# A two-layer RWKV kernel: work moved between its state stage, its feed-forward stage and the head of the next tile

## The chip, the cores and the metric

One core of a Trainium2 chip runs the whole program. The metric is the device time in microseconds, here of three runs of the kernel before. Engine names below are those of the profile: PE is TensorE, PEld its weight load, DVE VectorE, ACT ScalarE, POOL GpSimd, SP SyncE.

## The reference

Two RWKV-6 layers in fp32 over x of shape (2, 512, 512), 32 heads of 16 channels. The second layer has the same form as the first:

```python
xa = ln(x); sx = shift(xa) - xa
xxx = tanh((xa + sx * maa_x) @ maa_w1)              # 5 groups of 32 columns
xw, xk, xv, xr, xg = xa + sx * (maa_f + xxx_f @ maa_w2_f)
w = exp(-exp(time_decay + tanh(xw @ decay_w1) @ decay_w2))
r, k, v = xr @ Wr.T, xk @ Wk.T, xv @ Wv.T; g = silu(xg @ Wg.T)
a = k_t[:, None] * v_t[None, :]                      # per head, for each token t
out_t = r_t @ (u * a + s);  s = a + w_t[:, None] * s
x = x + (groupnorm(out) * g) @ Wo.T
xc = ln(x); xk2, xr2 = xc + (shift(xc) - xc) * (fmaa_k, fmaa_r)
x = x + sigmoid(xr2 @ fWr.T) * (square(relu(xk2 @ fWk.T)) @ fWv.T)
```

The initial state and the initial shifted rows come from 18 rows of a second input.

## The kernel before, in words

The 512 tokens are cut into tiles of 128, so there are 4 tiles in each layer and 8 in all (`tile`, n = 0 to 7). Channels lie on the 128 partitions: 4 channel groups by 2 batches make C = 8 columns blocks of 128 tokens. Each engine has its own queue, written out by hand, and semaphores order them; every engine goes through its queue strictly in the order written, apart from what the profile shows of PE.

The recurrence is computed by doubling. Level i joins blocks of 2^i tokens. `scale_level` (L846, DVE) multiplies the right half of r (RB) and the left half of k (KB) by the decay of the neighbouring half and halves the decay tile WT; `copy_halves` (L360, ACT) copies the other halves. Below 16 tokens (levels 0 to 3, and the diagonal) the outputs are made pair by pair, in 17 chunks of 512 columns: POOL multiplies r and k (`products`, L249), PE sums over the 16 channels of a head with a matmul against HEAD into one of two PSUM banks EX (`sum_pairs`, L567), DVE multiplies the sum with v and reduces it (`use_pairs`, L871). The banks alternate, so sum c waits until DVE has read sum c - 2. The product buffers PR are three and from chunk 6 on five.

From 16 tokens on (levels 4, 5, 6, and level 7, which carries the state to the next tile) k and v are turned by PE into rows of tokens. There are 16 turns, `TURNS`, in the order of levels 4 (8 turns), 7 (2), 5 (4), 6 (2). For each turn four matmuls give k transposed times v (`kv_pair`, L582), DVE masks the result to the heads (L949, into ST), and four matmuls apply it to r (`apply_pair`, L600, into PO); level 7 updates STATE instead (L956, L958). `kv_pair` interleaves the matmuls of two turns, which at levels 4 and 5 read 32 rows each of two different row groups of the array; `apply_pair` interleaves two turns that write 32 columns each of two different column groups. L642 is the carry product, STATE applied to r; L674 adds the pair part OE to PO with an identity matmul and closes the state stage. `transposes` (L556) turns k for the next level.

The stages of a tile, in PE's order: the head (chunks 9 to 16 of the pairs, with `mix` W and `mix` K of the next tile's time mixing among them, L619 to L636), the state stage (L638 to L676, with `mix` V, R, G, `decay_hidden` and the key projection of the next tile among the turns), then the next tile's projections around the group norm and the output projection Wo, then the feed-forward stage or FFN (L704 to L735: Wfk, Wfr, Wfv, with chunks 0 to 8 of the next tile's pairs and `hidden` of the tile after). `mix` (L523) is eight matmul instructions with 32 rows; DVE scales each mix (`scale_mix`, L829), POOL adds xa (`add_mix`, L238). `fk_in`, `fr_in` mark the inputs of Wfk and Wfr (`toward`, L815). FGATE (L1040) is the last DVE step of the FFN, and POOL adds it to x (L295).

## Time and profile before

| | |
|---|---|
| median of 3 runs | 1159.13 us (1156.84 to 1160.5) |
| profiled execution, its own time | 1160.73 us |
| its span | 1158.9 us |
| TensorE clock, mean granted | 0.920 |
| PE, PEld | 1025.8 us (89%), 712.0 us (61%) |
| DVE, ACT, POOL | 688.2 us (59%), 306.8 us (26%), 297.5 us (26%) |

Busy time is the time in which an engine executes anything. Tiles begin their carry products (L642) at 128.60, 269.66, 403.93, 534.58, 667.92, 808.98, 943.26 and 1064.02 us, so that tiles of one and the same work take between 130.7 and 141.1 us. A granted clock of 1.00 is 2.4 GHz and 0.50 is 1.2 GHz. An fp32 matmul is two MATMUL instructions in the trace, a transpose is one.

### The profile page before, as it was taken

To read this page: it belongs to the slowest core of one execution; us is meant where nothing else is said; L and a number is where in the kernel's file an instruction comes from. 1 tells how busy PE (TensorE), PEld (TensorE's weight loads), DVE (VectorE), ACT (ScalarE), POOL (GpSimd) and SP (SyncE) were. 2 spreads that over 40 slices of the span, in tenths; PEclk is the share of its full clock that TensorE was granted. 3 is DMA by queue.
4 is the path that set the end of the run, shared out by engine and by line. 5 is a ranking of instruction groups with operands and counts; after the bars stand their busy time and mean duration, and the time that the engine had idled before them with its cause. 6 is when DMAs were issued, how large, how long until landed. Compare 5 with 4: busy or idle time off the path is not lost.

```text
span 1158.9 us, 13936 instructions
## 1 busy us (share of the span) xinstructions
PE 1025.8 (89%) x5232; PEld 712.0 (61%) x5232; DVE 688.2 (59%) x1135; ACT 306.8 (26%) x470; POOL 297.5 (26%) x196
## 2 busy tenths in 40 slices
PE   4977899998999799998999899998999989997747
PEld 2763586646775387745776377754877458764624
DVE  3248644856557863868458744667538685478440
ACT  1132104421233114322134212422143310541111
POOL 0334210542014420433114410234204241143000
PEclk9788699988999899998999879996999989999868
DMA  9100000000000003100012100000000000000000
GB/s 362 42 0 1 1 1 1 1 0 0 0 0 0 1 1 105 73 1 1 1 37 73 36 1 1 1 1 18 0 0 0 18 1 1 1 1 19 1 1 18
DMA packets 4768, 23.74 MB, mean 20 GB/s; under 512 B 560, under 2 KB 1200, under 8 KB 2544
## 3 DMA queue, kind: packets, MB, share of 16 engines
q1 hardware_dynamic: 4720, 23.08, 5.4%
q8 instruction: 32, 0.52, 0.2%
q14 instruction: 16, 0.13, 0.0%
HBM read 20.98 MB, written 2.10 MB: 20 GB/s over the span
## 4 chain that ended last, share of the span: by engine, by line
PE 59%; DVE 26%; issue 12%; ACT 2%; DVEq 0%; DMA 0%; POOLq 0%; POOL 0%; SPq 0%
PE PT L485 10%; PE PO L494 8%; PE EX L595 6%; PE PM L534 5%; PE EX L579 5%; PE PM L494 4%; PE PO L614 4%; DVE KB L867 3%; PE PM L485 3%; DVE QB L885 3%; PE PT L558 3%; DVE RD L894 2%; DVE MX L818 2%; DVE MX L840 2%; DVE RB L865 2%
## 5 line engine op out<-in xcount | busy, mean ns | idle before, releaser
L949 DVE TENSOR_TENSOR ST<-EX,CONST 128x512 f32<-128x512 f32 x128 | 83.0, 685 | 102.2 <-PE EX L595 101.9
L242 POOL TENSOR_TENSOR MX<-MX,XA 128x1024 f32<-128x1024 f32 x40 | 86.9, 2174 | 206.7 <-DVE MX L840 206.7
L270 POOL TENSOR_TENSOR PR<-RB,KB 128x512 f32<-128x512 f32 x80 | 110.2, 1391 | 113.7 <-DVE WT L869 63.0
L579 PE MATMUL EX<-PR,CONST 128*128 128x512 f32 x160 | 94.7, 688 | 39.0 <-DVE QB L885 25.8
L885 DVE TENSOR_TENSOR QB<-EX,VB 128x512 f32<-128x512 f32 x112 | 76.9, 687 | 63.4 <-PE EX L579 61.0
L264 POOL TENSOR_TENSOR PR<-RB,KB 128x512 f32<-128x512 f32 x16 | 23.3, 1474 | 306.2 <-ACT RB L354 306.2
L840 DVE SCALAR_TENSOR_TENSOR MX<-PM,VEC,SX 128x256 f32<-128x256 f32 x160 | 68.2, 478 | 48.9 <-PE PM L534 46.4
L579 PEld LDWEIGHTS EX<-PR,CONST 128*128 128x128 f32 x160 | 29.7, 211 | 77.9 <-issue 44.2
L534 PE MATMUL PM<-TH,MAA 32*128 32x256 f32 x256 | 73.3, 431 | 1.6 <-ACT THB L329 0.7
L894 DVE TENSOR_REDUCE RD<-QB 128x64 f32<-128x512 f32 (+2 forms) x104 | 71.3, 686 | 3.6
L614 PE MATMUL PO<-ST,RB 128*32 128x128 f32 (+1 forms) x896 | 69.8, 284 | 1.1 <-DVE ST L949 1.1
L579 PE MATMUL EX<-XM,CONST 128*128 128x512 f32 x80 | 53.9, 762 | 18.8 <-DVE QB L885 18.7
L865 DVE TENSOR_TENSOR RB<-RB,WT 128x512 f32<-128x512 f32 x56 | 52.7, 941 | 29.8 <-ACT RB L354 24.2
L485 PE MATMUL PT<-MX,Wv 128*128 128x256 f32 x256 | 62.4, 406 | 8.4 <-ACT KB L337 8.4
L595 PE MATMUL EX<-VT,SQ 32*128 32x128 f32 x768 | 65.3, 298 | 4.0 <-DVE ST L949 3.2
L534 PEld LDWEIGHTS PM<-TH,MAA 32*128 32x128 f32 x256 | 50.4, 207 | 25.3 <-issue 16.0
L485 PE MATMUL PO<-MX,Wfk 128*128 128x256 f32 x256 | 60.8, 394 | 4.2 <-DVE MX L818 4.2
L485 PE MATMUL PT<-MX,Wk 128*128 128x256 f32 x256 | 64.1, 396 | 0.0
L595 PEld LDWEIGHTS EX<-VT,SQ 32*128 32x128 f32 x768 | 54.8, 200 | 14.1 <-issue 9.5
L485 PEld LDWEIGHTS PT<-MX,Wv 128*128 128x128 f32 x256 | 51.5, 204 | 19.3 <-issue 6.9
L494 PE MATMUL PO<-Wo,XM 128*128 128x512 f32 x128 | 59.1, 616 | 3.3 <-DVE XM L985 3.3
L614 PEld LDWEIGHTS PO<-ST,RB 128*32 128x32 f32 (+1 forms) x896 | 53.9, 117 | 10.7 <-DVE ST L949 4.8
(116 smaller groups left out, 1723.7 us busy)
## 6 DMA issues: line engine op xcount, KB each, us to landing
Wk<-squares SPq DMA_DIRECT2D x2, 1024.0 KB, 7.6
Wv<-squares SPq DMA_DIRECT2D x2, 1024.0 KB, 7.4
Wr<-squares SPq DMA_DIRECT2D x2, 1024.0 KB, 8.5
Wg<-squares SPq DMA_DIRECT2D x2, 1024.0 KB, 9.5
Wo<-squares SPq DMA_DIRECT2D x2, 1024.0 KB, 11.8
Wfk<-squares SPq DMA_DIRECT2D x2, 1024.0 KB, 12.5
Wfr<-squares SPq DMA_DIRECT2D x2, 1024.0 KB, 13.3
Wfv<-squares SPq DMA_DIRECT2D x2, 1024.0 KB, 14.2
```

Source lines behind the costliest of these rows:

```text
L242: nc.gpsimd.tensor_tensor(mx[:, :, :, :], mx[:, :, :, :], XA[:, :, :, 1:T + 1], ALU.add).then_inc(s["mixed"], 1)
L270: nc.gpsimd.tensor_tensor(o[:, :].rearrange("p (k t s) -> p k t s", t=h, s=h), r.unsqueeze(3).broadcast_to(shape), k.unsqueeze(2).broadcas ...
L485: last = nc.tensor.matmul(out_ps[:, go * BT:(go + 1) * BT], w[:, gi, go * P:(go + 1) * P], rhs[:, gi * BT:(gi + 1) * BT], start=(gi == 0), ...
L494: last = nc.tensor.matmul(out_ps[:, b * E:(b + 1) * E], lhs[:, g * BT + b * T:g * BT + (b + 1) * T], w[:, g, :], start=(g == 0), stop=(g = ...
L534: last = nc.tensor.matmul(PM[:, g * BT:(g + 1) * BT], w2[:, g * P:(g + 1) * P], th, start=True, stop=True)
L579: last = nc.tensor.matmul(EX[c % 2][:, :], HEAD, PR[BUFFER[c]][:, :], start=True, stop=True)
L595: last = nc.tensor.matmul(EX[(NCH + t + d) % 2][:, j * P:(j + 1) * P], kt_rows(ORDER.index(i), c)[lo:lo + wide, :], VT[lo:lo + wide, c, :] ...
L614: last = nc.tensor.matmul(PO[lo:lo + wide, c * P:(c + 1) * P], RB[i % 4][:, c * T + lo:c * T + lo + wide], ST[(t + d) % NST][:, j, :], sta ...
L840: last = nc.vector.scalar_tensor_tensor(out=mx[:, g, :, :], in0=PM[:, g * BT:(g + 1) * BT].rearrange("p (b t) -> p b t", b=B), scalar=VEC[ ...
L885: nc.vector.tensor_tensor(out[:, :].rearrange("p (k t s) -> p k t s", t=h, s=h), EX[c % 2][:, :].rearrange("p (k t s) -> p k t s", t=h, s= ...
L894: chain(nc.vector.tensor_reduce(out=part[:, k0:k0 + nb, :], in_=QB[:, :].rearrange("p (k t s) -> p k t s", t=h, s=h), axis=AX.X, op=ALU.add))
L949: nc.vector.tensor_tensor(ST[t % NST][:, :, :], EX[(NCH + t) % 2][:, :].rearrange("p (c j) -> p c j", c=C // 2), hmask, ALU.mult).then_inc ...
```

## The change

In the head, `mix` W and `mix` K are gone, and three more of the pair chunks: EARLY goes from 9 to 12. They are issued in the FFN of the tile before: PE's order there is now Wfr, sums 5 and 6, Wfr, sum 7, `turn_v`, `hidden`, Wfv's first half, sums 8 and 9, `mix` W, Wfv's second half, sums 10 and 11, `mix` K. DVE's order in the FFN follows it: level 0's scaling comes after the input of Wfk instead of before the second layer norm's output is read, levels 2 and 3 come before the pairs 2 and 4, and the scaling of mix W and of mix K stand before pair 9 and behind pair 11. POOL makes 14 products ahead instead of 12, begins them only when DVE has normalised the rows, adds mix W and K behind product 16, and K only when level 6 is scaled. ACT copies the halves of levels 2 and 3 one step earlier.

In the state stage, the 8 turns of level 4 are ordered by half instead of by pairs of blocks: turns 0 to 3 are the four blocks of the first half, 4 to 7 those of the second. `state_products` interleaves the matmuls of four turns, of rows 0, 32, 64 and 96, into four banks (EX0, EX1 and both banks of PM); `apply` interleaves four turns that write columns 0, 32, 64 and 96. The first `state_products` comes ahead of the carry product, and the carry product stands between it and `apply`. Levels 5 and 7 and 6 keep pairs; their order on PE, and that of the mixes V, R, G and the key columns, is written out anew.

Cut to its core (empty lines, the removed `kv_pair`, `apply_pair` and turn loop, which are in the listing above, and the new semaphores are left out):

```diff
-VEC_FIRST, VEC_LAYER, VEC_TILE = 49, 12, 74
+VEC_FIRST, VEC_LAYER, VEC_TILE = 56, 12, 74
...
+        KV_BANKS = [EX[0][:, :], EX[1][:, :], PM[:, 0:BANK], PM[:, BANK:2 * BANK]]
...
-            for q in range(0, blocks, 2):
-                TURNS += [(i, q + d, h) for h in range(2) for d in range(min(2, blocks))]
+            step = min(blocks, 4)
+            TURNS += [(i, q, h) for h in range(2) for q in range(step)]
         NTURN = len(TURNS)
-        NPAIR = NTURN // 2
-        APPLIED = [sum(u[0] != LEVELS for u in TURNS[t % 2:t + 1:2]) for t in range(NTURN)]
-        NAPPLY = APPLIED[-1]
+        QUADS = 2 * (T // (2 << PAIR_LEVELS))
+        GROUP = [t % 4 if t < QUADS else t % 2 for t in range(NTURN)]
+        KV_COUNT = [GROUP[:t + 1].count(GROUP[t]) for t in range(NTURN)]
+        KV_TILE = [GROUP.count(r) for r in range(4)]
+        APPLY_GROUP = [GROUP[t] if TURNS[t][0] != LEVELS else None for t in range(NTURN)]
+        APPLY_COUNT = [APPLY_GROUP[:t + 1].count(GROUP[t]) for t in range(NTURN)]
+        APPLY_TILE = [APPLY_GROUP.count(r) for r in range(4)]
         FIRST_TURN = [[u[0] for u in TURNS].index(i) for i in ORDER]
-        AHEAD = 12
-        MIX_AFTER_PRODUCT = [12, 15]
-        MIX_AFTER_SUM = [10, 12]
-        MIX_AFTER_USE = [9, 11]
-        MIX_AFTER_TURN = {1: F_V, 5: F_R, 9: F_G}
-        DECAY_AFTER_TURN = 3
-        KEY_AFTER_TURN = {10: 0, 11: 1, 13: 2}
+        AHEAD = 14
+        MIX_AFTER_PRODUCT = [NCH, NCH]
+        MIX_AFTER_MASK = {9: F_V, 13: F_R, 15: F_G}
         NEXT_K_AT = 13
-        SCALE4_AT = 12
-        EARLY = CH_END[2]
-        KT_AFTER_TURN = {1: 1, 5: 2, 9: 3}
+        SCALE4_AT = 13
+        NKEY = 3
+        EARLY = CH_END[2] + 3
...
-            def first_products(m, after, lo, hi):
+            def first_products(m, after, lo, hi, normed=0):
                 pool.wait_ge(s["k_copied"], m + 1)
                 pool.wait_ge(s["r_copied"], m + 1)
+                if after:
+                    pool.wait_ge(s["normed_c"], m)
+                    pool.wait_ge(s["normed_a"], normed)
                 products(m, after, lo, hi)
...
+                        if f == F_K:
+                            pool.wait_ge(s["scaled"], (n + 1) * LEVELS)
                         add_mix(m, f)
...
-                    first_products(m, True, 0, AHEAD)
+                    first_products(m, True, 0, AHEAD, p + 1 if lp is not None else m + 1)
...
+                    for r in range(4):
+                        before = GROUP[:FIRST_TURN[j - 1]].count(r)
+                        if before:
+                            act.wait_ge(kv_ready[r], n * KV_TILE[r] + before)
...
                 take_kt(n, 1)
+                take_kt(n, 2)
                 if nxt:
                     decay_hidden_tanh(m)
-                for j in range(2, len(ORDER)):
-                    take_kt(n, j)
+                take_kt(n, 3)
...
                     weight_a(p, lp)
                 if nxt:
+                    copy_halves(m, 2)
                     take_gate(m)
                 ffn = KTS[1]
                 act.wait_ge(s["fk_ready"], n + 1)
...
                 act.wait_ge(s["fk_relu"], n + 1)
                 nc.scalar.activation(ffn, ffn, ACT.Square).then_inc(s["fk_squared"], 1)
                 if nxt:
-                    copy_halves(m, 2)
+                    copy_halves(m, 3)
                 act.wait_ge(s["fr_ready"], (n + 1) * B)
                 nc.scalar.activation(FGATE, PM[:, :], ACT.Sigmoid).then_inc(s["fr_gate"], 1)
                 if nxt:
                     take_vt(m)
-                    copy_halves(m, 3)
                 if lp is not None:
                     hidden_tanh(p)
...
                         last = nc.tensor.matmul(EX[c % 2][:, :], HEAD, PR[BUFFER[c]][:, :], start=True, stop=True)
                     last.then_inc(s["pairs_summed"], 1)
...
+            def state_products(n, turns):
                 for j in range(C // 2):
...
+                    for t in turns:
+                        i, q, h = TURNS[t]
+                        lo, wide = (0, P) if i == LEVELS else (2 * (1 << i) * q, max(1 << i, DM))
                         c = h * (C // 2) + j
...
+                        last = nc.tensor.matmul(KV_BANKS[GROUP[t]][:, j * P:(j + 1) * P], kt_rows(ORDER.index(i), c)[lo:lo + wide, :],
                                                 VT[lo:lo + wide, c, :], start=True, stop=True)
                         if j == C // 2 - 1:
...
+                            last.then_inc(kv_ready[GROUP[t]], 1)
+            def apply(n, turns):
+                pe.wait_ge(s["kv_masked"], n * NTURN + turns[-1] + 1)
                 for j in range(C // 2):
...
+                    for t in turns:
+                        i, q, h = TURNS[t]
                         c = h * (C // 2) + j
                         w = 1 << i
                         lo, wide = (2 * w * q, 2 * w) if w < DM else (2 * w * q + w, w)
                         last = nc.tensor.matmul(PO[lo:lo + wide, c * P:(c + 1) * P], RB[i % 4][:, c * T + lo:c * T + lo + wide],
...
+                                                ST[t % NST][:, j, :], start=False, stop=False, skip_group_check=True)
                         if j == C // 2 - 1:
...
+                            last.then_inc(applied[GROUP[t]], 1)
+            def turn_k(n, j):
+                for h in range(2):
+                    pe.wait_ge(s["kt_copied"], n * 2 * len(ORDER) + 2 * j)
+                    transposes(KB[ORDER[j] % 3], h, s["kt_ready"])
+            def key_columns(m, l, groups):
+                pe.wait_ge(s["kt_copied"], m * 2 * len(ORDER))
+                project(m, l, F_K, "Wk", PT, "k_ready", groups)
             def tile(n, l, tau, ln, lp, opens, t0p):
                 m, p = n + 1, n + 2
                 nxt = ln is not None
-                at = EARLY
-                for f, upto in enumerate(MIX_AFTER_SUM):
-                    sum_pairs(n, at, upto)
-                    at = upto
-                    if nxt:
-                        mix(m, f)
-                sum_pairs(n, at, NEXT_K_AT)
+                sum_pairs(n, EARLY, NEXT_K_AT)
                 for h in range(2):
                     pe.wait_ge(s["scaled"], n * LEVELS + 4)
...
                 sum_pairs(n, NEXT_K_AT, NCH)
                 pe.wait_ge(s["tiles_done"], n + 1)
+                pe.wait_ge(s["pairs_used"], (n + 1) * NCH)
+                if nxt:
+                    pe.wait_ge(s["mix_scaled"], m * 2 * NF + 2 * F_K + 2)
+                pe.wait_ge(s["kt_copied"], n * 2 * len(ORDER) + 2)
+                state_products(n, (0, 1, 2, 3))
                 pe.wait_ge(s["scaled"], (n + 1) * LEVELS)
                 pe.wait_ge(s["halves_copied"], (n + 1) * 2 * LEVELS)
                 for c in range(C):
                     last = nc.tensor.matmul(PO[:, c * P:(c + 1) * P], RB[LEVELS % 4][:, c * T:(c + 1) * T], STATE[:, c, :],
                                             start=(c % (C // 2) == 0), stop=False, skip_group_check=True)
                 last.then_inc(s["carry_used"], 1)
...
+                turn_k(n, 1)
+                pe.wait_ge(s["left_cleared"], n + 1)
+                apply(n, (0, 1, 2, 3))
+                pe.wait_ge(s["kv_masked"], n * NTURN + 4)
+                state_products(n, (4, 5, 6, 7))
+                pe.wait_ge(s["kv_masked"], n * NTURN + 6)
+                pe.wait_ge(s["kt_copied"], n * 2 * len(ORDER) + 4)
+                state_products(n, (8, 9))
+                turn_k(n, 2)
+                apply(n, (4, 5, 6, 7))
+                if nxt:
+                    pe.wait_ge(s["kv_masked"], n * NTURN + 8)
+                    mix(m, F_V)
+                pe.wait_ge(s["kv_masked"], n * NTURN + 10)
+                pe.wait_ge(s["kt_copied"], n * 2 * len(ORDER) + 6)
+                state_products(n, (10, 11))
+                turn_k(n, 3)
+                if nxt:
+                    decay_hidden(m)
+                apply(n, (10, 11))
+                pe.wait_ge(s["kv_masked"], n * NTURN + 12)
+                state_products(n, (12, 13))
+                if nxt:
+                    mix(m, F_R)
+                    key_columns(m, ln, (0,))
+                apply(n, (12, 13))
+                pe.wait_ge(s["kv_masked"], n * NTURN + 14)
+                pe.wait_ge(s["kt_copied"], (n + 1) * 2 * len(ORDER))
+                state_products(n, (14, 15))
+                if nxt:
+                    mix(m, F_G)
+                    key_columns(m, ln, (1,))
+                apply(n, (14, 15))
+                if nxt:
+                    key_columns(m, ln, (2,))
...
-                    project(m, ln, F_K, "Wk", PT, "k_ready", range(len(KEY_AFTER_TURN), G))
+                    project(m, ln, F_K, "Wk", PT, "k_ready", range(NKEY, G))
...
-                    sum_pairs(m, 5, 6)
+                    sum_pairs(m, 5, 7)
                 by_rows(PM, flat(MX[1]), W["Wfr"], s["fr_ready"], (1,))
                 if nxt:
-                    sum_pairs(m, 6, 7)
+                    sum_pairs(m, 7, 8)
                     turn_v(m)
+                if lp is not None:
+                    pe.wait_ge(s["fr_gate"], n + 1)
+                    hidden(p, lp)
                 pe.wait_ge(s["fk_squared"], n + 1)
                 pe.wait_ge(w_loaded["Wfv"], (l + 1) * 16)
                 by_rows(PO, KTS[1], W["Wfv"], s["fv_ready"], (0,))
                 if nxt:
-                    sum_pairs(m, 7, 8)
+                    sum_pairs(m, 8, 10)
+                if lp is not None:
+                    mix(p, F_W)
                 by_rows(PO, KTS[1], W["Wfv"], s["fv_ready"], (1,))
-                if lp is not None:
-                    pe.wait_ge(s["fr_gate"], n + 1)
-                    hidden(p, lp)
-                if nxt:
-                    sum_pairs(m, 8, EARLY)
+                if nxt:
+                    sum_pairs(m, 10, EARLY)
+                if lp is not None:
+                    mix(p, F_K)
...
-                at = EARLY
-                for f, upto in enumerate(MIX_AFTER_USE):
-                    use_pairs(n, at, upto)
-                    at = upto
-                    if nxt:
-                        scale_mix(m, ln, f)
-                use_pairs(n, at, SCALE4_AT)
+                use_pairs(n, EARLY, SCALE4_AT)
...
-                    if t >= NST:
-                        dve.wait_ge(s["applied_1" if t % 2 else "applied_0"], n * NAPPLY + APPLIED[t - NST])
-                    nc.vector.tensor_tensor(ST[t % NST][:, :, :], EX[(NCH + t) % 2][:, :].rearrange("p (c j) -> p c j", c=C // 2), hmask, ALU.mult).then_inc(s["kv_masked"], 1)
+                    dve.wait_ge(kv_ready[GROUP[t]], n * KV_TILE[GROUP[t]] + KV_COUNT[t])
+                    if t >= NST and TURNS[t - NST][0] != LEVELS:
+                        dve.wait_ge(applied[GROUP[t - NST]], n * APPLY_TILE[GROUP[t - NST]] + APPLY_COUNT[t - NST])
+                    nc.vector.tensor_tensor(ST[t % NST][:, :, :], KV_BANKS[GROUP[t]].rearrange("p (c j) -> p c j", c=C // 2), hmask, ALU.mult).then_inc(s["kv_masked"], 1)
...
-                    if nxt and t in MIX_AFTER_TURN:
-                        scale_mix(m, ln, MIX_AFTER_TURN[t])
+                    if nxt and t in MIX_AFTER_MASK:
+                        scale_mix(m, ln, MIX_AFTER_MASK[t])
...
                     normalise(flat(SQ), A_ROWS, t0p, s["normed_a"])
-                if nxt:
-                    scale_level(m, 0)
                 dve.wait_ge(s["turned_c"], n + 1)
...
                     start_history()
                 if nxt:
+                    scale_level(m, 0)
+                toward(XC, MX[1], l, V_FR, s["fr_in"])
+                if nxt:
                     scale_level(m, 1)
-                    first_pairs(m, ln, 0, 1)
-                toward(XC, MX[1], l, V_FR, s["fr_in"])
-                if nxt:
-                    first_pairs(m, ln, 1, 4)
-                if nxt:
+                    first_pairs(m, ln, 0, 2)
+                    scale_level(m, 2)
+                    first_pairs(m, ln, 2, 4)
+                    scale_level(m, 3)
                     first_pairs(m, ln, 4, 5)
                 if lp is not None:
                     dve.wait_ge(s["fk_ready"], n + 1)
                     difference_a(p, lp)
                 if nxt:
-                    scale_level(m, 2)
-                    first_pairs(m, ln, 5, 7)
-                    scale_level(m, 3)
-                    first_pairs(m, ln, 7, 8)
+                    first_pairs(m, ln, 5, 9)
+                if lp is not None:
+                    scale_mix(p, lp, F_W)
+                if nxt:
+                    first_pairs(m, ln, 9, 10)
                 dve.wait_ge(s["fr_gate"], n + 1)
                 dve.wait_ge(s["fv_ready"], (n + 1) * B)
                 nc.vector.tensor_tensor(FGATE, FGATE, PO[:, :], ALU.mult).then_inc(s["ffn_gated"], 1)
                 if nxt:
-                    first_pairs(m, ln, 8, EARLY)
+                    first_pairs(m, ln, 10, EARLY)
+                if lp is not None:
+                    scale_mix(p, lp, F_K)
```

The prologue issues `mix(1, F_W)` and `mix(1, F_K)` behind its pairs, and their scaling likewise.

## Rows read from the trace of the kernel before

**Rows 1.** The page: span, busy time, clock by fortieths, chain by engine.

```profile
span 1158.9 us, 13936 instructions
PE 1025.8 (89%) x5232; PEld 712.0 (61%) x5232; DVE 688.2 (59%) x1135; ACT 306.8 (26%) x470; POOL 297.5 (26%) x196
...
PEclk9788699988999899998999879996999989999868
...
PE 59%; DVE 26%; issue 12%; ACT 2%; DVEq 0%; DMA 0%; POOLq 0%; POOL 0%; SPq 0%
```

**Rows 2.** The chain in order of time, tile 2's state stage: start us, us, what.

```profile
403.93 2.02 PE PO L642 x16
...
424.43 1.92 PE PM L534 x8
426.35 1.92 PE PT L485 x8
...
438.44 1.96 PE PO L614 x16
440.40 2.00 PE PO L674 x16
```

**Rows 3.** The same chain, heads of tiles 1 and 2, state stages of 1 and 4.

```profile
240.38 1.73 PE PM L517 x8
...
269.66 3.78 PE PO L642 x16
...
307.93 2.00 PE PO L674 x16
...
377.82 1.73 PE PM L517 x8
379.55 1.84 PE PM L519 x8
...
667.92 3.78 PE PO L642 x16
...
711.50 2.00 PE PO L674 x16
```

**Rows 4.** The timeline, tile 3's first turns: start us, us, what [idle before].

```profile
536.78 1.16 PE L595 MATMUL EX<-VT,SQ 32*128 32x128 f32 x16 [0.18 <-issue]
...
537.87 1.09 PE L558 MATMUL PT<-CONST,KB 128*128 128x128 f32 x8
538.01 1.29 DVE L949 TENSOR_TENSOR ST<-EX,CONST 128x512 f32<-128x512 f32 x2 [0.77 <-PE EX L595]
...
540.08 0.37 PE L534 MATMUL PM<-TH,MAA 32*128 32x256 f32 x1
...
540.08 0.39 PE L595 MATMUL EX<-VT,SQ 32*128 32x128 f32 x4
...
540.29 0.37 PE L534 MATMUL PM<-TH,MAA 32*128 32x256 f32 x1
```

**Rows 5.** Busy time in stretches: length, PE, PEld, DVE, ACT, POOL, clock, DMA.

```profile
269.60:273.60 4.00, 3.94 (x18) 3.73 (x20) 2.59 (x4) 0.00 (x0) 1.23 (x1) 0.50 0.00 0
...
671.70:711.50 39.80, 39.37 (x321) 31.74 (x321) 17.94 (x32) 3.75 (x7) 6.73 (x4) 0.85 0.00 1
```

**Rows 6.** The page's groups of instructions: count | busy us, mean ns | idle before.

```profile
L885 DVE TENSOR_TENSOR QB<-EX,VB 128x512 f32<-128x512 f32 x112 | 76.9, 687 | 63.4 <-PE EX L579 61.0
...
L840 DVE SCALAR_TENSOR_TENSOR MX<-PM,VEC,SX 128x256 f32<-128x256 f32 x160 | 68.2, 478 | 48.9 <-PE PM L534 46.4
```

**Rows 7.** The timeline again, tile 2's FFN and tile 3's head.

```profile
485.93 1.10 PE L579 MATMUL EX<-PR,CONST 128*128 128x512 f32 x2 [1.06 <-DVE OE L877]
...
508.66 1.22 DVE L1040 TENSOR_TENSOR MX<-MX,PO 128x1024 f32<-128x1024 f32 x1 [2.02 <-PE PO L494]
...
523.16 1.97 DVE L865 TENSOR_TENSOR RB<-RB,WT 128x512 f32<-128x512 f32 x1
...
530.38 0.69 DVE L865 TENSOR_TENSOR RB<-RB,WT 128x512 f32<-128x512 f32 x1
```

57 lines of the change are left out of this document (8 added, 49 removed).

## The prediction

> **What bounds the kernel now.** I read the page first. PE is busy for 89% of the span and has 59% of the chain, DVE 26% [rows 1]. So most of a tile is PE's queue end to end, and in some stages DVE's. The clock line shows where: it dips once in nearly every tile [rows 1]. The chain in order of time, read next, places the dip in the head and at the start of the state stage: the carry product L642 takes 2.02 us in tile 2 [rows 2] and 3.78 us in tiles 1 and 4 [rows 3], with the same sixteen instructions. The state stage (start of L642 to start of L674) is 36.5 us in tile 2 [rows 2], 38.3 in tile 1 and 43.6 in tile 4 [rows 3]. Tile 0 has the 43.6 again, tile 5 the 38.3, tiles 3 and 6 the 36.5. At full clock PE hardly idles there, so that stage is the sum of PE's instructions. The head is the other case: from the gate product (L1040) at 508.66 [rows 7] to the first state products at 536.78 [rows 4] are 28.1 us, in which DVE works off pairs, two mixes and three scalings, and PE waits for it. The change acts on both.
>
> **The FFN and the head, per tile, at full clock.** A pair costs DVE two instructions of 0.69 us and their gaps, 1.4 us; the scaling of a mix is four instructions of 0.48 by the mean, 1.7 us as they overlap [rows 6]. One scaling of a level is 1.5 to 1.7 us when DVE is alone (0.69 for the first product) and begins with 1.97 where POOL works on SBUF too [rows 7]: level 4 then took 4.4 us from 523.16 on, by the row and the rows between it and the next pair. After the change DVE has, from the gate product on: the gate 1.2, pairs 10 and 11 2.8, mix K 1.7, pair 12 1.4, level 4 3.3, pair 13 1.4, level 5 1.55, pair 14 1.4, level 6 1.5, pair 15 1.4, the multiply of pair 16 0.7, and 0.25 to PE. The sum is 18.6 us. Level 4's 3.3 is chosen between 1.6 (alone) and 4.4: only mix W's addition on POOL meets it now, and the new wait keeps mix K's addition off levels 5 and 6. 28.1 - 18.6 = 9.5 us go from behind the gate. Ahead of it PE gets `hidden`, which stood behind Wfv and now runs before it (1.73 + 1.84, 3.6 us) [rows 3], mix W (1.9) [rows 2] and one more sum (0.5, half of a sum pair's time): 6.0 us. Mix K and sums 10 and 11 run under DVE's 18.6 and cost nothing there; without that cover they would be 2.9 us. The saldo is -3.5 us.
>
> Two waits inside the FFN move. Sum 3 waited 1.06 us for DVE [rows 7]. Level 0's scaling now stands between the inputs of Wfk and Wfr; DVE has time in hand before Wfk's input is wanted, but the input of Wfr and level 1's scaling now both precede pair 0, and POOL's products meet them. The wait may vanish (-1.1) or become 0.5 longer; I take -0.2. Sum 7 needs pair 5 used, and pair 5 now comes behind the whole of levels 2 and 3 and the difference of the next first norm (some 3 us). I find DVE 0 to 1.8 us late there, and take +0.9. Queued behind sum 7 on PE are `turn_v`, `hidden` and Wfv, so this delays all. Per tile then -3.5 - 0.2 + 0.9 = -2.8, with ends at -3.5 - 1.7 - 1.1 = -6.3 and -3.5 + 1.1 + 0.5 + 1.8 = -0.1. Six tiles have it in full (-17), the seventh FFN has neither `hidden` nor mixes and gets half, -1.4. Sum -18.
>
> **The head at half clock.** In tile 1 the head from `hidden` to the carry product takes 269.66 - 240.38 = 29.3 us, in tile 2 403.93 - 377.82 = 26.1 [rows 2, 3]. Tile 5 repeats tile 1. The mixes that ran at 1.2 GHz there now run inside the FFN, where the clock was full, and what is left for PE in the head is far from bounding it. -3.2 twice: -6.
>
> **The state stage, per tile, at full clock.** Before, the 36.5 us of tile 2 less the carry product (2.0) and 0.2 behind it are 34.3 us from the first state products to L674 [rows 2], and the carry lay under DVE's last pairs. After, the stage begins when DVE has used pair 16, and the carry comes behind it, in the open. PE's queue then: four quads (two of state products, two of apply) 4q; carry 2.0; three transposes 3.0 (1.1 each with the overlap off) [rows 4]; level 7's products 2.0 and level 6's 1.9, the shape of the carry; level 5's four pairs of turns 1.0 each, 4.0, sixteen instructions from 536.78 to 537.87 [rows 4]; level 6's apply 1.9; three mixes 5.8, three key columns 5.8, `decay_hidden` 1.9, the last kinds by their rows [rows 2]. Together 28.3 + 4q. One wait is new: level 7's products need masks 4 and 5 out of the banks, which begin when the second quad ends and take 1.29 for two [rows 4]; nothing of PE stands between, so +1.4. Before, a mix on other rows of the array ran beside a pair: between 540.08 and 540.29 one instruction of mix V and four of the pair start [rows 4]. After, the mixes have full-width or waiting work as neighbours, and that 1.0 us of overlap is gone; it is in the sum already.
>
> q is not in the trace, since nothing runs in fours. Its bounds: 32 instructions at the pair's rate of 1.0 us for 16 are 2.0 us; twice the pair's rate is 1.0. The nearest row is the mix beside a pair, five MATMULs in 0.21 us, 43 ns each: 32 of them are 1.4 us. I take 1.4. Then the stage is 28.3 + 5.6 + 1.4 = 35.3 against 34.3: +1.0 per tile, +7 over seven, and +8 with the small gaps between steps, which the sum leaves out. With q at 1.0 it is -0.6 per tile, with 2.0 it is +3.4. So at full clock the quads' gain is more than spent on the carry that lost its cover. In tile 7, without mixes, the masks bound the stage before and after: 0.
>
> The Trainium skill ("TensorE: Matmul & The Clock Gate", Part 1) says that matmuls never start closer than about 25 ns however short they are. By that q is no less than 0.8 us, an estimate from that page; the closest spacing in the trace is the 43 ns of rows 4, and no row here comes near the page's floor.
>
> **The clock at the start of the state stage.** Against the 36.5 of tile 2, entering at 1.2 GHz cost tiles 1 and 5 1.8 us each, tiles 0 and 4 7.1 each [rows 2, 3] and the last some 2.4: 20 us in all. After the change PE has only sums 14 to 16 in the last 12 us of the head, so I expect the half clock at every entry. What differs is what follows. In tile 1 PE had the carry, full width, for 3.8 us, and then the clock was 1.00 again: 0.50 in 269.60 to 273.60 [rows 5]. In tile 4 the same carry did not lift it, and the pairs of 32-row products, transposes, the mix and the 32-column applies behind it went on at 1.2 GHz: 0.85 as the mean of 39.8 us is a half clock for 12 of them [rows 5]. Now the entry is a quad, which fills all four row groups, the carry, transposes and a quad of columns. I take tile 1's case plus the quad's own slower run, 2.5 us per tile, 8 x 2.5 = 20: no change. Ends: 0 and 7.1 per tile, -20 and +37.
>
> **The sum.** -18 - 6 + 8 + 0 = -16 on the profiled execution's own 1160.7 us: 1144.7. That execution is 1.6 us above the median shown, so I say 1144.
>
> **Rivals.** *The clock stays down* (slower): what stands at the entry lifts the clock no better than tile 4's sequence did, and each tile pays 7.1. Price +37: 1181. It decides from 4.5 us of loss per tile on, where the -16 is eaten. For it: PE is emptier ahead of the entry than it ever was. Against: tile 1's carry lifted the clock at once. Chance 0.15.
>
> *The quads run no faster than pairs* (the change doesn't do what it says): q = 2.0, +3.4 instead of +1.0 per tile, +17: 1161, no change or slightly slower. For it: the pair's 62 ns per MATMUL with its weight load may already be an issue rate. Against: 43 ns in rows 4. Chance 0.13.
>
> *DVE bounds the FFN*: every end of that part at its bad side, -0.1 instead of -2.8 per tile, +17: 1161. For it: DVE gets 7.6 us of work more there, and contention with POOL moves to the second norm's difference. Against: DVE idled 2.0 us ahead of the gate product [rows 7]. Chance 0.12.
>
> *Better than forecast*: q = 1.0 and the FFN's waits gone, -12 and -10: 1122. Chance 0.10.
>
> **How the numbers follow.** The forecast, 1130 to 1156, has 0.50. The range 1120 to 1173 leaves out most of the clock rival and half of the best case, some 0.2. A measurement here tells 0.3%, 3.5 us, from no change. Faster: forecast 0.50, better 0.10, and about a quarter of the two middle rivals, 0.66. Same: 0.12, most of the rest of these. Slower: the clock rival 0.15 and 0.07 of the others, 0.22.
>
> **What would show it.** In the trace after: from the gate product to the first state products some 18.6 us instead of 28.1; the wait ahead of sum 7; `state_products` of 32 MATMULs in 1.4 us at full clock (2.0 kills the quads, 1.0 makes the forecast too high); a wait of 1.4 us ahead of level 7's products; L642 at 3.8 us in every tile, and the clock back within some 5 us. If L642 is at 2.0 in most tiles, or if the clock is at half for over 8 us of most state stages, the forecast is wrong by more than its range.

## The result: slower by 0.7%, and the profile after

The median of five runs is 1168.45 us (1164.25 to 1170.86) against 1159.13 before; the ratio is 1.0069 with a 95% interval of 1.0036 to 1.0102. The forecast was 1144 us and faster. The time lies inside the stated range, on the wrong side. The profiled execution took 1164.25 us with a span of 1162.4.

The page after, in its first lines, against those of [rows 1]:

```profile
span 1162.4 us, 13865 instructions
PE 995.0 (86%) x5232; PEld 688.9 (59%) x5232; DVE 693.6 (60%) x1135; ACT 307.1 (26%) x470; POOL 296.1 (25%) x196
...
PEclk9787799997999899997999989997899979998768
...
PE 53%; DVE 27%; issue 15%; ACT 3%; DVEq 1%; POOL 1%; DMA 0%; POOLq 0%; SPq 0%
```

PE is busy for 31 us less, about what quads save (1.0 us each, four in a tile), and the span is 3.5 us longer: PE lost its place on the chain to waiting (53% instead of 59%). The next table is worked out from the timelines of both kernels, as sums over the tiles: the start of one named instruction to the start of the next.

| stretch (us, sum) | before | after | difference |
|---|---|---|---|
| first Wfk matmul to gate product, 7 tiles | 197.2 | 256.8 | +59.6 |
| gate product to next first state products, 7 | 200.3 | 124.3 | -76.0 |
| first state products to join (L674, now L695), 8 | 279.9 | 300.2 | +20.3 |
| join to first Wfk matmul, 8 | 318.4 | 318.2 | -0.2 |

So the FFN and the head together won 16.4 us and the state stage lost 20.3. The carry product belongs to the third stretch only after the change; before, it lay in the second. In tile 3, in the timeline after (start us, length us, engine, line, what, and in brackets the idle time ahead and its end; L591 is a pair sum, L1062 the gate product, L653 the carry product, L601 state products, L616 apply, L970 the masks):

```profile
486.66 1.96 PE L591 MATMUL EX<-PR,CONST 128*128 128x512 f32 x4 [1.17 <-DVE OE L904]
...
502.67 1.10 PE L591 MATMUL EX<-XM,CONST 128*128 128x512 f32 x2 [1.15 <-DVE QB L912]
...
519.24 1.22 DVE L1062 TENSOR_TENSOR MX<-MX,PO 128x1024 f32<-128x1024 f32 x1 [1.29 <-PE PO L506]
...
526.28 2.37 DVE L892 TENSOR_TENSOR RB<-RB,WT 128x512 f32<-128x512 f32 x1
...
536.96 0.58 PE L601 MATMUL EX<-VT,SQ 32*128 32x128 f32 x2 [2.08 <-issue]
...
538.98 3.78 PE L653 MATMUL PO<-STATE,RB 128*128 128x128 f32 x16
542.56 1.47 PE L570 MATMUL PT<-CONST,KB 128*128 128x128 f32 x8
...
543.95 1.08 PE L616 MATMUL PO<-ST,RB 128*32 128x128 f32 x32
...
547.50 2.05 PE L601 MATMUL EX<-VT,KT 128*128 128x128 f32 x16 [1.36 <-DVE ST L970]
...
554.31 1.16 PE L601 MATMUL EX<-VT,SQ 32*128 32x128 f32 x16 [0.96 <-DVE ST L970]
...
574.47 1.73 PE L695 MATMUL PO<-CONST,OE 128*128 128x128 f32 x14
```

Three things are to be seen. The carry product takes 3.78 us where [rows 2] have 2.02, and now stands in the open: PE begins the stage at 536.96 with a quad that takes 2.0 us (to 538.98), and the first apply comes at 543.95, 7.0 us later. A quad of applies at full clock is 32 instructions in 1.08 us. And two waits for masks, 1.36 and 0.96 us, answer to none before.

The same kernel in stretches (length, busy time of PE, PEld, DVE, ACT, POOL with counts, granted clock, DMA share, GB/s):

```profile
519.20:537.00 17.80, 11.56 (x34) 4.66 (x32) 17.30 (x28) 4.08 (x7) 9.66 (x6) 0.80 0.00 0
529.60:543.20 13.60, 10.34 (x56) 7.05 (x57) 10.22 (x18) 2.60 (x5) 3.43 (x2) 0.51 0.00 1
...
804.80:846.50 41.70, 39.08 (x337) 31.42 (x338) 18.07 (x33) 3.63 (x7) 7.82 (x5) 0.82 0.00 0
```

From the gate product on DVE is busy 17.3 of 17.8 us. The clock is at 1.2 GHz from 529.6 to 543.2, half of it inside the state stage. The last line is tile 5's state stage, where the clock fell again in the middle and the stage took 41.7 us instead of 37.5.

### The profile page after: what moved, and what is told of

The parts are those of the page before. It is cut to its first block, busy times and chain, and to the rows that moved or that the text cites. A ratio compares the mean times of both kernels' runs of the same rounds, so it can differ in the third digit from the quotient of the medians.

```text
span 1162.4 us, 13865 instructions
## 1 busy us (share of the span) xinstructions
PE 995.0 (86%) x5232; PEld 688.9 (59%) x5232; DVE 693.6 (60%) x1135; ACT 307.1 (26%) x470; POOL 296.1 (25%) x196
## 4 chain that ended last, share of the span: by engine, by line
PE 53%; DVE 27%; issue 15%; ACT 3%; DVEq 1%; POOL 1%; DMA 0%; POOLq 0%; SPq 0%
PE PT L497 10%; PE PO L506 9%; PE EX L601 5%; PE PM L497 5%; PE PM L546 5%; DVE QB L912 4%; DVE MX L845 4%; PE PO L616 4%; PE EX L591 3%; DVE RD L921 3%; DVE KB L894 3%; PE PT L570 2%; DVE RB L892 2%; PE PO L653 2%; PE PM L554 2%
## 5 line engine op out<-in xcount | busy, mean ns | idle before, releaser
L278 POOL TENSOR_TENSOR PR<-RB,KB 128x512 f32<-128x512 f32 x80 | 108.3, 1365 | 147.0 <-PE EX L591 104.4
L970 DVE TENSOR_TENSOR ST<-EX,CONST 128x512 f32<-128x512 f32 x96 | 62.5, 686 | 118.3 <-PE EX L601 94.9
L591 PE MATMUL EX<-PR,CONST 128*128 128x512 f32 x160 | 90.8, 669 | 41.8 <-DVE QB L912 26.6
L272 POOL TENSOR_TENSOR PR<-RB,KB 128x512 f32<-128x512 f32 x16 | 21.0, 1334 | 261.0 <-DVE SQ L831 206.0
L591 PEld LDWEIGHTS EX<-PR,CONST 128*128 128x128 f32 x160 | 29.7, 206 | 79.3 <-issue 70.2
L546 PE MATMUL PM<-TH,MAA 32*128 32x256 f32 x256 | 67.8, 406 | 2.4 <-DVE MX L867 1.0
L601 PE MATMUL EX<-VT,SQ 32*128 32x128 f32 x512 | 44.4, 321 | 29.3 <-DVE QB L912 10.9
L591 PE MATMUL EX<-XM,CONST 128*128 128x512 f32 x80 | 50.5, 717 | 18.4 <-DVE QB L912 18.2
L601 PEld LDWEIGHTS EX<-VT,SQ 32*128 32x128 f32 x512 | 37.7, 220 | 47.3 <-issue 40.0
L546 PEld LDWEIGHTS PM<-TH,MAA 32*128 32x128 f32 x256 | 47.1, 194 | 22.8 <-issue 12.2
L278 POOL TENSOR_TENSOR XM<-RB,KB 128x512 f32<-128x512 f32 x40 | 53.1, 1335 | 27.1 <-PE EX L591 27.1
L497 PEld LDWEIGHTS PO<-MX,Wfk 128*128 128x128 f32 x256 | 50.3, 197 | 14.9 <-DVE MX L845 4.6
```

The source lines that it names most:

```text
L278: nc.gpsimd.tensor_tensor(o[:, :].rearrange("p (k t s) -> p k t s", t=h, s=h), r.unsqueeze(3).broadcast_to(shape), k.unsqueeze(2).broadcas ...
L497: last = nc.tensor.matmul(out_ps[:, go * BT:(go + 1) * BT], w[:, gi, go * P:(go + 1) * P], rhs[:, gi * BT:(gi + 1) * BT], start=(gi == 0), ...
L546: last = nc.tensor.matmul(PM[:, g * BT:(g + 1) * BT], w2[:, g * P:(g + 1) * P], th, start=True, stop=True)
L591: last = nc.tensor.matmul(EX[c % 2][:, :], HEAD, PR[BUFFER[c]][:, :], start=True, stop=True)
L601: last = nc.tensor.matmul(KV_BANKS[GROUP[t]][:, j * P:(j + 1) * P], kt_rows(ORDER.index(i), c)[lo:lo + wide, :], VT[lo:lo + wide, c, :], s ...
L970: nc.vector.tensor_tensor(ST[t % NST][:, :, :], KV_BANKS[GROUP[t]].rearrange("p (c j) -> p c j", c=C // 2), hmask, ALU.mult).then_inc(s["k ...
```

## The experiments

The kernels were timed in three groups, each on one chip beside the kernel before: early_only, state_only, carry_first and fill (where the kernel before had 1156.68 us), early_carry_late, short_masks, pairs_in_after and early_fill (1159.7), before_fill, carry_fill and sum7_later (1160.31). Across groups the ratios compare better than the medians. The last column is from one profiled execution each, the stage from first state products to join tile by tile; that of early_only took 1151.97 us, 9 above its median, and that of before_fill 1148.07, 4 above.

| kernel | ratio to before (95%) | median us | state stage, tiles 0 to 7, us |
|---|---|---|---|
| before | 1 | 1159.13 | 39.8 34.5 34.2 34.2 39.8 34.5 34.2 28.7 |
| the change | 1.0069 (1.0036 to 1.0102) | 1168.45 | 38.3 38.2 37.0 37.5 37.8 41.7 37.2 32.6 |
| early_only | 0.985 (0.9797 to 0.9904) | 1142.78 | 40.0 34.3 34.2 34.4 34.1 34.1 34.2 30.1 |
| state_only | 1.0149 (1.0105 to 1.0194) | 1175.45 | 37.7 41.9 37.5 36.1 37.5 41.8 37.5 29.2 |
| carry_first | 1.0002 (0.9981 to 1.0024) | 1158.16 | 34.7 34.7 35.8 35.8 40.7 34.7 35.8 30.8 |
| fill | 1.001 (0.9974 to 1.0046) | 1156.33 | 39.4 36.5 34.5 34.5 36.2 40.9 39.2 31.5 |
| early_carry_late | 1.009 (1.0057 to 1.0123) | 1169.81 | 38.5 38.2 38.6 38.2 38.5 39.3 38.4 33.4 |
| short_masks | 0.9698 (0.9666 to 0.9729) | 1125.18 | 31.5 31.6 32.6 32.6 31.5 31.7 32.6 27.7 |
| pairs_in_after | 1.0167 (1.0129 to 1.0206) | 1178.94 | 39.3 39.5 39.1 39.5 39.5 39.3 39.4 32.9 |
| early_fill | 0.9782 (0.9755 to 0.981) | 1134.48 | 34.1 34.1 34.2 34.2 34.1 34.1 34.2 30.1 |
| before_fill | 0.9858 (0.9812 to 0.9904) | 1144.29 | 34.1 34.1 34.2 34.2 34.1 34.1 34.2 30.0 |
| carry_fill | 0.9994 (0.9973 to 1.0015) | 1158.53 | 39.2 35.9 35.8 39.1 40.7 35.9 34.4 30.3 |
| sum7_later | 0.976 (0.9729 to 0.9792) | 1132.83 | 34.1 34.1 34.2 34.2 34.1 34.1 34.2 30.1 |

**The two halves of the change by themselves.** early_only has the head and the FFN of the change and the state stage of before; state_only the reverse.

```diff
 # early_only, against the changed kernel
-                state_products(n, (0, 1, 2, 3))
...
-                apply(n, (0, 1, 2, 3))
+                for t in range(NTURN):
...
+                    if t % 2:
+                        kv_pair(n, t - 1)
```

> Only the head and FFN part of the change: pairs 9 to 11 and mixes W, K early, DVE, POOL and ACT orders with them; the state stage is that of before, carry product under DVE's last pairs, turns in pairs. Theory A (the head part gains about 1.1 us per tile at full clock and 8 us in all from the clock in the head, and what it costs is that the state stage is now always entered at 1.2 GHz): the narrow pairs behind the carry don't lift the clock, so each state stage takes 39 to 43 us from the carry on as in tiles 0 and 4 before, and the kernel 1165 to 1180 us. Theory B (the loss comes from the new order of the state stage alone, its uncovered carry and its waits for masks): the state stages stay at 36.5 us in most tiles and the kernel comes to 1140 to 1146 us.

> Only the state stage of the change: quads, first quad ahead of the carry product, the new order; head and FFN are those of before. Theory A: the head keeps PE busier, so tiles 2, 3 and 6 enter at full clock with some 34 to 35 us from first state products to the join, tiles 0, 1, 4, 5 at half clock with 37 to 38; kernel 1155 to 1163 us. Theory B (the order of the state stage costs by itself): 37 us also where the clock is full at entry, kernel 1170 to 1180 us.

One half is 1.5% faster and the other 1.5% slower. Theory A is wrong on early_only: the clock is back at 2.4 GHz within 0.5 us of the first state products in every tile but tile 0, where it stayed at 1.2 GHz for 12.5 us and the stage took 40.0. The timeline of its tile 3 shows why (L640 is the carry product, L599 the state products):

```profile
531.95 2.05 PE L583 MATMUL EX<-XM,CONST 128*128 128x512 f32 x2 [0.69 <-DVE QB L889]
534.03 3.75 PE L640 MATMUL PO<-STATE,RB 128*128 128x128 f32 x16
537.71 1.39 PE L599 MATMUL EX<-VT,SQ 32*128 32x128 f32 x16
539.03 1.09 PE L562 MATMUL PT<-CONST,KB 128*128 128x128 f32 x8
```

The carry runs at 1.2 GHz, but ahead of the first state products, while DVE still has its last pairs, and behind it the clock is full: transposes take 1.09 us, and six of the eight stages 34.1 to 34.4 us. DVE's cover hides about half of the slow carry: the first products start 1.6 to 1.8 us after DVE's last product with v in tiles 0 to 5, against 0.24 to 0.42 in early_fill below. Theory B fits the times of early_only (forecast 1140 to 1146, measured 1142.78) and of state_only (1170 to 1180, measured 1175.45). Its reason holds only in part: in state_only's tiles 2 and 3 the clock was full when the stage began and fell 0.1 and 1.3 us later, and fill (below) shows the same order at 34.5 us where the clock stays.

**The carry product's place.** Two kernels, one in each direction: carry_first is the changed kernel with the carry ahead of the first quad, early_carry_late is early_only with it behind the first pair.

```diff
 # carry_first
+                for c in range(C):
+                    last = nc.tensor.matmul(PO[:, c * P:(c + 1) * P], RB[LEVELS % 4][:, c * T:(c + 1) * T], STATE[:, c, :],
...
                 state_products(n, (0, 1, 2, 3))
-                for c in range(C):
-                    last = nc.tensor.matmul(PO[:, c * P:(c + 1) * P], RB[LEVELS % 4][:, c * T:(c + 1) * T], STATE[:, c, :],
```

> The changed kernel with the carry product moved ahead of the first quad, so that it lies under DVE's last pairs as before the change. Theory A (the uncovered carry is 2.0 us of PE at full clock and 3.6 at half): 2 to 3.6 us less per tile between use of the last pair and the join, kernel 1140 to 1152 us. Rival (the carry fills time in which PE would wait for the first four masks, 2.6 us, so its place is free; the quad of applies would wait instead): within 5 us of the changed kernel, 1163 to 1173 us.

> early_only with one thing moved: the carry product comes behind the first pair of state products (turns 0 and 1) instead of ahead of it. Theory A (the carry ahead of the first products costs nothing, since it runs while DVE has its last pairs to do, and it lifts the clock in that cover): the first products start 1.5 to 2 us earlier but at half clock, the state stage from first products to join grows from 34.2 us by 4 to 5, kernel 15 to 25 us above early_only, 1158 to 1168 us. Rival (the place of the carry is free, as the masks have to be waited for anyway): within 5 us of early_only, 1138 to 1148 us.

early_carry_late turns 1142.78 into 1169.81 us (0.985 into 1.009, 2.4%): with this one move the kernel is as slow as the changed one. Each of the seven full stages, which now have the carry inside, is 38.2 to 39.3 us, with the clock at 1.2 GHz in its first 4.7 to 7.1 us. Its first pair takes 2.08 and its carry 3.34 us in the open:

```profile
537.24 2.08 PE L599 MATMUL EX<-VT,SQ 32*128 32x128 f32 x16 [2.24 <-DVE QB L890]
539.25 3.34 PE L650 MATMUL PO<-STATE,RB 128*128 128x128 f32 x16
```

carry_first wins 10 us on the changed kernel by the medians, 8 by the ratios, less than the 16 expected at the least (it ended at 1158.16, above 1152). Its stages are 17.4 us shorter in sum, but the slow carry ends late, as in early_only, and the stretch from gate product to first state products is 6.6 us longer (130.9 against 124.3). Its timeline shows the stage, with the clock full from 530.9 on:

```profile
530.89 0.38 PE L601 MATMUL EX<-VT,SQ 32*128 32x128 f32 x2
...
532.00 1.09 PE L570 MATMUL PT<-CONST,KB 128*128 128x128 f32 x8
534.79 1.08 PE L616 MATMUL PO<-ST,RB 128*32 128x128 f32 x32 [1.70 <-DVE ST L970]
...
538.34 2.05 PE L601 MATMUL EX<-VT,KT 128*128 128x128 f32 x16 [1.36 <-DVE ST L970]
...
545.15 1.16 PE L601 MATMUL EX<-VT,SQ 32*128 32x128 f32 x16 [0.96 <-DVE ST L970]
546.25 1.56 PE L570 MATMUL PT<-CONST,KB 128*128 128x128 f32 x8
547.73 3.11 PE L554 MATMUL PM<-MX,DEC 128*64 128x256 f32 x8
```

A quad of state products takes 1.1 us (530.89 to 532.00), then PE waits for four masks. The three waits are 4.0 us, just what four quads save (1.0 us each). And behind the third wait the clock falls (the granted clock is at 1.2 GHz from 15.8 to 19.2 us of this stage): transposes 1.56, `decay_hidden` 3.11 us instead of the 1.87 of its kind.

**Are the waits the masks' length?** short_masks leaves part of the work out: for turns 0 to 9 DVE masks one of the four blocks of columns, and the rest of ST is zero, so the kernel doesn't compute the layers. PE's instructions are those of carry_first.

```diff
-                    nc.vector.tensor_tensor(ST[t % NST][:, :, :], ...
+                    part = 1 if t < 10 else C // 2
+                    nc.vector.tensor_tensor(ST[t % NST][:, 0:part, :], ...
```

> carry_first with the masks of turns 0 to 9 done on one of four blocks of columns only, the rest of ST being zero: part of the masking is left out. Theory A (quads deliver four turns at once to DVE, whose four masks take 2.6 us, and PE waits 1.7, 1.4 and 1.0 us for them in each tile): the three waits vanish or nearly, the stage from first state products to join falls from 35 to 31 or 32 us, kernel 1125 to 1138 us. Rival (the waits are semaphores' and order's, not the masks' length): the stage stays above 34 us, kernel above 1148 us.

The stage falls to 31.5 to 32.6 us, and of the three waits 0.56 and 0.17 us are left:

```profile
398.51 2.05 PE L601 MATMUL EX<-VT,KT 128*128 128x128 f32 x16 [0.56 <-DVE ST L971]
404.53 1.16 PE L601 MATMUL EX<-VT,SQ 32*128 32x128 f32 x16 [0.17 <-DVE ST L971]
```

1125.18 us against carry_first's 1158.16: 33 us for masks that are 0.69 us each. Of the 31 us that the stages lose in sum, 9 are tile 4's, which here keeps its clock (40.7 against 31.5 us). Quads would pay if DVE could follow.

**What a quad is worth against two pairs.**

```diff
-                state_products(n, (0, 1, 2, 3))
+                state_products(n, (0, 1))
+                state_products(n, (2, 3))
```

The same was done to the other three quads, the applies among them.

> The changed kernel with each quad split into two pairs that follow each other, everything else in its place. Theory A (a quad saves 1.0 us of PE each, but part of it comes back as waits for the masks, which start later): PE's instructions grow by 4 us per tile, the waits shrink by 1 to 2, and a first apply of two turns can start earlier; the stage 39 to 40 us instead of 37 to 38, kernel 1178 to 1190 us. Rival (all of the quads' gain is eaten by waits): within 5 us of the changed kernel, 1163 to 1173 us.

10.5 us slower than the changed kernel, the stage 39.5 us in place of 37.5 in tile 3. So the quads as such are a gain of some 1.3 us per tile (10.5 by 8), a third of the 4.0 that they save on PE. Part of the rest went to the masks, for which PE is idle 2.5 to 2.8 us of a changed stage (tiles 0 to 6) and 1.3 to 1.8 of this one; the clock fell in both, and its share isn't split off.

**The clock by itself.** Matmuls on constants keep PE busy in the head; they write into PO ahead of the carry product, which overwrites them.

```diff
+            def fill(count):
+                for _ in range(count):
+                    nc.tensor.matmul(PO[:, 0:2 * P], HEAD, CONST[:, 0:2 * P], start=True, stop=True, skip_group_check=True)
...
-                sum_pairs(n, NEXT_K_AT, NCH)
+                sum_pairs(n, NEXT_K_AT, NCH - 2)
+                pe.wait_ge(s["tiles_done"], n + 1)
+                fill(6)
+                sum_pairs(n, NCH - 2, NCH - 1)
+                fill(4)
+                sum_pairs(n, NCH - 1, NCH)
```

> The changed kernel with 14 matmuls of 128 rows by 256 columns on constants added in the head, six ahead of sum 15, four ahead of sum 16, four behind it, into PO, which is free there; their results are overwritten. Theory A (PE is nearly idle in the last 12 us of the head, the clock falls to 1.2 GHz there and costs 3 us of every state stage): L653 takes 2.0 us in most tiles, the stage from first state products to join comes to 34 us, kernel 1140 to 1150 us, although PE has more to do. Rival (the clock at entry doesn't depend on that, or the filling delays the sums as much as it wins): 1165 to 1180 us.

> carry_first (quads, carry product ahead of them) with the ten matmuls of early_fill. It differs from early_fill in the state stage alone: quads and their order against pairs and the old order, both entered at full clock. Theory A (the four quads save 4 us of PE and the three waits for masks, 1.7, 1.4 and 1.0 us, take 4 us back): stage 34.5 to 36 us against 34.2, kernel 1133 to 1150 us, the upper end if the clock falls in the waits. Rival (quads pay once the clock is full): 1115 to 1128 us.

> The kernel before with eleven matmuls of 256 columns on constants added in the head (eight behind sum 13, two ahead of sum 16, one behind it), into PO. If the half clock at the entry of the state stage is what tiles 0, 1, 4 and 5 lose (7.1, 1.8, 7.1, 1.8 us) and the head's clock another 3 us in two tiles, the state stages from the carry on all take 36.5 us and the kernel 1138 to 1146 us. That leaves some 5 to 10 us between it and early_fill (1134 us), which is then the worth of the moved pairs and mixes at full clock. If the clock isn't the cause: 1155 us or more.

> early_only with ten matmuls on constants added in the head, six ahead of sum 15 and four ahead of sum 16, into PO. Theory A (the carry product runs at 1.2 GHz in early_only, 3.8 us instead of 2.0, and ends after DVE's last pair, so the first state products come 1.8 us late): the gate product to first state products takes 17.8 us instead of 19.5, the clock is full at entry, kernel 1125 to 1135 us. Rival (the filling delays sums 15 and 16, or the clock falls later inside the state stage, where pairs are narrow): 1140 us or more.

With the old state stage the filling does what was expected: the seven full stages are at 34.1 to 34.2 us in before_fill and in early_fill. The last, without mixes, has 3.7 us of waits, loses the clock for 10 us and takes 30.0 and 30.1. From gate product to first state products early_fill takes 17.9 to 18.6 us in tiles 0 to 5, where early_only took 18.5 to 20.1: its carry runs at full clock and no longer ends late. before_fill gains 1.4% with eleven useless matmuls per tile, early_fill reaches 1134.48 us. Between the two lie 9 to 10 us, the worth of the moved pairs and mixes. The stretches show early_fill's tiles 3 and 7, fill's tiles 3 and 5, and carry_fill's tile 6:

```profile
527.10:561.30 34.20, 33.67 (x321) 27.72 (x321) 18.33 (x33) 3.63 (x7) 7.78 (x4) 1.00 0.00 1
...
1038.60:1068.70 30.10, 26.36 (x264) 22.56 (x264) 13.48 (x21) 3.26 (x6) 1.26 (x1) 0.83 0.00 1
```

```profile
533.40:567.90 34.50, 32.03 (x337) 26.30 (x338) 18.23 (x33) 3.64 (x7) 7.89 (x5) 1.00 0.00 1
798.30:839.20 40.90, 38.30 (x337) 30.68 (x337) 18.03 (x33) 3.64 (x7) 7.78 (x4) 0.83 0.00 0
```

```profile
939.80:974.20 34.40, 30.23 (x321) 24.48 (x321) 18.27 (x33) 3.63 (x7) 7.95 (x5) 1.00 0.00 1
```

With the new state stage it doesn't hold. fill and carry_fill enter at full clock (the carry takes 2.0 to 2.1 us in nearly every tile), tile 3 of fill shows that the new order costs 34.5 us at full clock, but in tile 5 the clock falls inside the stage, to 0.83 on average, and the stage takes 40.9 us. fill won 12 us on the changed kernel by the medians, 7 by the ratios (whose intervals overlap), and missed its 1150; carry_fill, expected at 1150 at the most, came to 1158.53. In carry_fill's profile one full stage kept the clock throughout, tile 6 with 34.4 us; tiles 1, 2 and 5 had it at 1.2 GHz for 3.4 us and took 35.8 to 35.9; tiles 0, 3 and 4 for 10 to 14 us and took 39.1 to 40.7. The waits for masks were the same in tiles 3 and 6. In the old order, with 0.4 us of waits, no full stage of the filled kernels lost the clock; tile 7, with 3.7, did. Why a given tile keeps it and the next doesn't isn't settled. In most tiles the first fall comes 13.5 to 16.1 us into the stage, during or behind the last wait for masks, but fill's tile 1 lost the clock 1.7 us into the stage, ahead of any such wait, and the same waits don't always bring a fall. That the waits cause the falls is argued, not shown.

The two kernels answer one more question. From gate product to first state products they take the same time (17.7 to 18.5 us in tiles 0 to 5), and at full clock their stages are 34.5 us with the carry behind the first quad and 34.4 with the carry ahead of it. So with quads and at full clock the carry's place is worth nothing: PE has to wait 1.7 us for the first four masks otherwise. What the place costs in the changed kernel is clock.

**The wait in the FFN.** sum7_later moves sum 7 behind the transposes of v in early_fill.

```diff
-                    sum_pairs(m, 7, 8)
                     turn_v(m)
+                    sum_pairs(m, 7, 8)
```

> early_fill with sum 7 behind the transposes of v instead of ahead of them. PE waited 1.2 us for DVE ahead of sum 7, with Wfv and hidden queued behind. If that wait is real, the transposes take 0.9 us of it: 0.9 less from Wfk to the gate in six tiles, kernel 5 us faster, 1128 to 1131 us. If DVE bounds the FFN behind it anyway: no change, 1133 to 1136 us.

From Wfk to the gate product 36.5 to 37.2 us instead of 37.4 to 37.7 (39.8 in tile 0), with 0.28 left of a wait of 1.16:

```profile
490.31 1.04 PE L562 MATMUL PT<-CONST,VB 128*128 128x128 f32 x8
491.63 1.10 PE L583 MATMUL EX<-XM,CONST 128*128 128x512 f32 x2 [0.28 <-DVE QB L898]
```

1132.83 us is 1.7 us less than early_fill where 5 were expected; the two were timed on different chips and the intervals of their ratios overlap (0.976 and 0.9782), so the size of this gain is uncertain. Its place in the trace is not: from Wfk to gate product it is 7.0 us less in seven tiles, of which 3.5 go again between join and Wfk, where tiles take 40.3 or 41.9 us in all these kernels for a reason that was not looked into. This kernel is 2.4% faster than the one before (0.976) and beats both.

## Why the prediction was wrong, step by step

The terms of the forecast against what the profiles give (tile by tile, against the tiles at full clock; rounded, us):

| term | forecast | measured |
|---|---|---|
| FFN and head at full clock | -18 | -8 |
| head at half clock | -6 | -4 |
| state stage's order at full clock, tiles 0 to 6 | +8 | +2 |
| clock at the state stage, tiles 0 to 6 | 0 (20 before, 20 after) | +8 (18 before, 26 after) |
| tile 7's state stage | 0 | +4 |
| sum | -16 | +2, and the spans differ by +3.5 |

The 18 us are tiles 0 to 6 from carry product to join, 272.6 us against 254.5 in before_fill; the 26 are 267.7 us from first state products to join against seven times 34.5. The forecast's 20 before had 2.4 for tile 7 in it. The last 1.5 us aren't split further. Two steps missed by 8 and 10 us, one in its mechanism and one in its size, and with tile 7 they turned the sign.

**The step whose mechanism failed is "the clock at the start of the state stage"**, the term booked as 20 us before, 20 us after, no change. The changed stages take 37.0 to 41.7 us in tiles 0 to 6 where the order costs 34.5 at full clock (fill, tiles 2 and 3), 3.7 us per tile on average against 2.5 forecast; the excess is in falls inside the stage, which it had not thought of (41.7 in tile 5). It was also wrong to count the loss as one that both orders pay alike. early_only has the same empty head, and behind its carry product the clock is full in seven tiles of eight; it pays some 1.5 us per tile for a carry that ends late, and tile 0. The prediction said that the carry lost its cover and priced the cover at 2.0 us of PE at full clock. In the pair order early_carry_late measures the whole, 27 us in 8 tiles. In the quad order the 2.0 is nothing at full clock (34.5 against 34.4), and what is lost is the time at 1.2 GHz in the open.

Tile 7 was set to 0, as its masks bound it before and after. It went from 28.7 to 32.6 us, with 6.6 us of idle time on PE instead of 4.1 and a mean clock of 0.76 instead of 0.88.

**The state stage at full clock** was forecast at +1.0 per tile with q at 1.4 us, -0.6 with q at 1.0. q is 1.0 to 1.1, so the row taken for it, the mix beside a pair [rows 4], was too slow by a third. The stage is 34.5 us at full clock (fill, tile 3), +0.3, so here the forecast was too pessimistic, although the wait for mask 9 (0.96 us), which stands behind both state updates on DVE, was missing from the sum. The wait for masks 4 and 5 was forecast at 1.4 and measured at 1.36.

**The FFN and the head at full clock** are the second step, right in kind and off in size: forecast at -2.8 us per tile, they gave -0.9 to -1.3 (from tile 2's first Wfk matmul to tile 3's first state products 56.4 before, 55.1 after), and -1.6 in the seventh, so some -8 where -18 was booked. That is as large a miss as the clock's. From the gate product on it was better than forecast, 17.8 us against 18.6, and 28.1 before. Ahead of the gate PE got 9.1 us instead of 6.7. The mis-sized term is the sum: one sum is two MATMUL instructions, 0.86 us of PE at full clock, and was taken for 0.5; and there are two more of them ahead of the gate, not one. That is 1.2 of the 2.4 us. The wait ahead of sum 7 was forecast at 0.9 and is 1.15; the wait ahead of sums 2 and 3 was forecast to shrink and stayed (1.17 against 1.06); the rest is in small gaps.

**The head at half clock** (-6) went the way forecast: the tiles that lost there, 32.8 us from gate to first state products before, take 18.5 now, as the others do within 0.8. Of the 4.6 us between 32.8 and the 28.2 of other tiles 1.5 were the slow carry's late end, which the prediction books with the state stage.

**The rivals.** The quads do what they say: "no faster than pairs" is refuted by 32 MATMULs in 1.08 us. The rival on DVE and the FFN had its price, -0.1 per tile, too high and was nearer than the forecast: -0.9 to -1.3, by the sums on PE more than by waits for DVE. The slower rival, the clock staying down for 7.1 us of loss in every tile, has the right place and the wrong mechanism and size: the clock came back within 3.2 to 6.5 us of the first quad in each tile, and the loss, falls inside the stage with it, is 3.7 us on average.

## What to carry to other kernels

Work that is hidden at its old place may do more than fill a gap: with the carry product under DVE's last pairs, PE's clock was back before the state products began in seven tiles of eight. Whether it was the kind of product or only the time for which PE was busy isn't separated by any run here. Before such a product is moved, look at its duration in the rows: at 3.8 us instead of 2.0 it is running at half clock, and moving it moves that loss into the open. And a faster burst on one engine needs a consumer that keeps up: four turns at once on PE met four masks of 0.65 us in a row on DVE, which gave back the 4 us of the quads (carry_first).

## What the runs showed of the hardware

Four row groups run at once in fp32: 32 MATMULs with 32 rows and 128 columns, each with its own weight load, in 1.0 to 1.1 us at 2.4 GHz and 2.0 us at 1.2 GHz. Four column groups take 1.08 us, against 1.07 for sixteen in pairs. The page "TensorE: Matmul & The Clock Gate" of the Trainium skill (Part 1) has about 25 ns as the least distance from one matmul's start to the next. The average here, 1.08 us by 32 or 34 ns, is above it, but the single starts aren't: the records have the four matmuls of one group 6 to 7 ns apart and the next group 0.11 us after. So the measurement doesn't bear the figure out as a floor for matmuls on different parts of the array. The 43 ns of [rows 4], which the prediction took for the closest spacing, was such an average too: the two matmuls of a pair start 7 ns apart there.

Useless matmuls pay: eleven per tile, 5.2 us in all, made the kernel before 1.4% faster, because PE's next stage then began at 2.4 GHz.

A small DVE copy can cost as much as a product: L839, 128x8, took 1.13 us after the change in tile 2's FFN (from 473.86 us on), while one of POOL's products ran (473.69 to 474.96), and 0.17 before, where POOL was idle beside it.
